# Causal self attention: zeros written by GpSimd over exponentials, in place of mask matmuls

### Which function is being tuned?

```python
attn = jnp.einsum('bnih,bjh->bnij', q, k)
causal = jnp.triu(jnp.ones((S, S), dtype=bool), 1)
attn = jnp.where(causal, -jnp.finfo(attn.dtype).max, attn)
attn = jax.nn.softmax(attn, axis=-1)
out = jnp.einsum('bnij,bjd->bind', attn, v)
out = out.reshape(B, S, N_HEADS * HEAD_DIM)
out = out @ w_proj.T + b_proj
```

### What does the change do?

The mask matmul after each diagonal block of the transposed scores goes. Once ScalarE has written a step's exponentials, GpSimd overwrites the part above the diagonal of each diagonal block with zeros, in place, and `attend` waits for these writes instead of for the exponentials. GpSimd's other operations of the unit are placed between the steps. The masks of the untransposed scores stay.

```diff
+        d_cut = Again(c_hi, EC * B)
...
+            def causal(u, i):
+                pool.wait_ge(d_exp, 10 * u + i + 1)
+                pool.nop(nofuse=True)
+                for bank, a, w, first in BLOCKS:
+                    if bank == i % 5:
+                        block = d_prob[:, i // 5, bank, first:first + P]
+                        last = nc.gpsimd.affine_select(out=block, in_=block, compare_op=ALU.is_ge, fill=0.0, base=0,
+                                                       pattern=[[1, P]], channel_multiplier=-1)
+                last.then_inc(d_cut.sem, 1)
+
             def unit(b, m):
-                final = isinstance(b, int) and b == B - 1
+                u, final = KC * b + m, isinstance(b, int) and b == B - 1
                 coming, keys_too = not (final and m >= 2), m == 1 and not final
                 cb, cm = next_unit(b, m, 2)
                 if coming:
                     begin(cb, cm + 1)
+                causal(u, 0)
+                if coming:
                     rotate(cb, cm + 1)
+                for i in range(1, 5):
+                    causal(u, i)
+                if coming:
                     low(cb, cm + 1)
+                causal(u, 5)
                 if keys_too:
                     begin(b + 1, 0)
-                if above(KC * b + m, 1):
+                causal(u, 6)
+                if above(u, 1):
                     low_out(*last_unit_of(b, m))
+                causal(u, 7)
                 if keys_too:
                     rotate(b + 1, 0)
+                causal(u, 8)
+                causal(u, 9)
...
             def scores_t(b, m, i):
...
-                        nc.tensor.matmul(banks[:, 4 + i % 2, first:first + n], d_ks[:, b % 2, h, bass.ts(j, P)],
-                                         d_qs[:, 4 * m + h, j * P:S], start=True, stop=False)
-                        last = nc.tensor.matmul(banks[:, 4 + i % 2, first:first + P], minus_inf[:, :], ident_bf[:, :],
-                                                start=False, stop=True)
+                        last = nc.tensor.matmul(banks[:, 4 + i % 2, first:first + n], d_ks[:, b % 2, h, bass.ts(j, P)],
+                                                d_qs[:, 4 * m + h, j * P:S], start=True, stop=True)
...
             def attend(u):
 
-                pe.wait_ge(d_exp, 10 * (u + 1))
+                pe.wait_ge(d_cut.sem, d_cut.past(10 * (u + 1)))
```

### What does the profiler show before the change?

One profiled execution on the slowest core, in us unless ns is written; L12 is line 12 of the kernel. 1 busy time (PEld: TensorE's weight loads), 2 busy tenths in 40 slices (PEclk: granted clock), 3 DMA queues, 4 the chain that ended last, 5 costly groups with the idle time before them and its releaser, 6 DMA issues.

```text
span 2397.4 us, 36613 instructions
## 1 busy us (share of the span) xinstructions
PE 1949.9 (81%) x12228; PEld 1018.5 (42%) x12228; DVE 1451.2 (61%) x2369; ACT 776.9 (32%) x1176; POOL 615.6 (26%) x432
## 2 busy tenths in 40 slices
PE   7996766589999966899995888888888588499980
PEld 3443433244344432555552333334343243367760
DVE  4567767764652373665655778888788644522217
ACT  3333344442233322544543222222222411412222
POOL 3100000049960013222211222222232000333323
PEclk9998898789999978999997999999999799599995
DMA  7212011213430000000010000000000213222225
GB/s 261 101 70 75 1 36 70 71 64 132 171 118 0 0 0 17 24 18 18 20 57 22 17 23 17 22 16 22 16 22 16 64 53 142 87 85 89 91 68 195
DMA packets 51587, 143.28 MB, mean 60 GB/s; under 512 B 8031, under 2 KB 15071, under 8 KB 47264
## 3 DMA queue, kind: packets, MB, share of 16 engines
q1 hardware_dynamic: 45248, 123.28, 14.9%
q0 software_dynamic: 6240, 18.62, 2.4%
HBM read 106.22 MB, written 31.20 MB: 57 GB/s over the span
## 4 chain that ended last, share of the span: by engine, by line
PE 50%; issue 24%; DVE 12%; POOL 6%; ACT 4%; DMA 2%; DVEq 1%; SPq 0%; POOLq 0%; ACTq 0%
PE banks L120 10%; PE banks L122 9%; PE banks L121 8%; POOL e_p L1649 5%; PE banks L892 4%; PE banks L894 4%; PE banks L1274 2%; PE banks L903 2%; PE banks L905 2%; DVE bn_raw L147 1%; PE banks L1240 1%; DVE d_nmax L1455 1%; PE banks L2190 1%; PE banks L214 1%; PE banks L1230 1%
## 5 line engine op out<-in xcount | busy, mean ns | idle before, releaser
L1649 POOL TENSOR_TENSOR e_p<-e_p,e_t 128x512 f32<-128x512 f32 x128 | 159.9, 1271 | 401.3 <-DVE e_t L1893 401.3
L892 PE MATMUL banks<-xT_hi,wc 128*128 (+1 forms) x512 | 194.7, 380 | 0.4 <-ACTq L944 0.4
L894 PE MATMUL banks<-xT_lo,wc 128*128 (+1 forms) x512 | 194.4, 380 | 0.0
L1887 DVE TENSOR_TENSOR e_p<-banks,e_cos 128x512 f32<-128x512 f32 x192 | 130.5, 680 | 50.5 <-PE banks L122 50.3
L120 PE MATMUL banks<-xgT,f_w 128*128 128x128 f16 x624 | 137.6, 227 | 0.7 <-issue 0.2
L122 PE MATMUL banks<-xgT,f_w 128*128 128x128 f16 x624 | 138.0, 227 | 0.0
L120 PE MATMUL banks<-eq_hi,ew_hi 128*128 128x512 f16 x256 | 98.2, 383 | 45.1 <-DVE e_t L1893 45.1
L121 PE MATMUL banks<-xgT,f_w 128*128 128x128 f16 x624 | 133.4, 220 | 0.0
L954 DVE SCALAR_TENSOR_TENSOR c_hid<-banks,tern,c_silu 128x512 f32<-128x512 f32 x64 | 48.4, 757 | 138.1 <-PE banks L894 138.0
L1893 DVE TENSOR_TENSOR e_t<-banks,e_sin 128x512 f32<-128x512 f32 x192 | 130.0, 677 | 0.0
L1455 DVE TENSOR_REDUCE d_nmax<-banks 128x1 f32<-128x384 f32 (+1 forms) x192 | 87.4, 502 | 49.0 <-PE banks L1242 48.9
(11 more groups left out here) (374 smaller groups left out, 5215.5 us busy)
## 6 DMA issues: line engine op xcount, KB each, us to landing
raw<-wc SPq DMA_DIRECT2D x24, 1024.0 KB, 4.8
e_raw<-we SPq DMA_DIRECT2D x48, 320.0 KB, 2.9
p_raw<-wf SPq DMA_DIRECT2D x16, 768.0 KB, 5.6
wsplit<-p_cut SPq DMA_DIRECT2D x16, 768.0 KB, 4.0
f_w<-wsplit SPq DMA_DIRECT2D x16, 768.0 KB, 6.3
f_back<-ybuf SPq DMA_DIRECT2D x8, 1024.0 KB, 13.0
xT_raw<-xT SPq DMA_DIRECT2D x4, 1024.0 KB, 16.5
wa_raw<-wa SPq DMA_DIRECT2D x4, 1024.0 KB, 10.4
```

Source lines behind the costliest of these rows:

```text
L892: nc.tensor.matmul(out, wc[:, KC * w + k, bass.ts(e, P)], xT_hi[:, k, bass.ts(b, S)], start=k == 0, stop=False)
L894: last = nc.tensor.matmul(out, wc[:, KC * w + k, bass.ts(e, P)], xT_lo[:, k, bass.ts(b, S)], start=False, stop=k == KC - 1)
L1649: nc.gpsimd.tensor_tensor(e_p[:, a, c, :], e_p[:, a, c, :], e_t2[:, c, :], ALU.add)\
L1887: nc.vector.tensor_tensor(e_p[:, a, c, :], banks[:, c, :], e_cos[:, c, :], ALU.mult).then_inc(e_rot, 1)
```

### What were the times without the change?

| | before |
|---|---|
| median of 3 runs | 2404.71 us (2395.38 to 2406.38) |
| profiled execution | 2399.27 us, span 2397.4 us |
| PE busy, whole span | 1949.9 us (81%) |
| DVE busy, whole span | 1451.2 us (61%) |
| ACT busy, whole span | 776.9 us (32%) |
| POOL busy, whole span | 615.6 us (26%) |
| 1100 to 1180 us of the span: PE, DVE, ACT, POOL busy | 75.98, 51.48, 37.71, 21.13 us |
| granted TensorE clock in that stretch | 0.98 |

### What was predicted before the run?

The prediction took VectorE's maxima, not TensorE, to pace the loop of scores. From 2404.7 us, minus 3 to 6 for masks, plus 6 to 12 for waits on selects, gave 2407 us, range 2392 to 2428.

### What happened to the run time?

Change in run time: +0.35%.

The change made the kernel slightly slower: 2407.04 us (median of 20 runs) against 2398.62 us for the kernel before, ratio 1.0035, interval 1.0025 to 1.0044. Taken again later beside another set of runs, it was 2405.42 us (10 runs) against 2398.47 us (22 runs), ratio 1.0030, interval 1.0021 to 1.0039. That is 7 to 8 us.

What follows compares the result with a forecast made beforehand.

Steps and rivals of the forecast that it cites:

- a small gain under a larger loss: Causal self attention: minus 3 to 6 us from removed masks, plus 6 to 12 us from units waiting on GpSimd.
- VectorE paces the loop of scores: Ten-step loop of scores: TensorE's weight loads sit idle 32.2 us, 22.6 us of it put down to VectorE's maxima.
- 3 to 6 us come back from the masks: Loop of scores: only masks of the first and some last steps come back, 0.2 to 0.4 us per unit.
- A select takes 0.3 to 0.4 us with its gaps: GpSimd: estimate for each of 256 added float32 selects, 5 to 6 us per unit.
- GpSimd ends near the start of the product, so units with a projection lose little: Units with a projection: selects should end near the product's start, 3.76 us after the projection's start, so little is lost.
- The first batch's four units and those with keys lose 1 to 2 us each, about six units, because the product waits for the last select: Units without a projection between or with two more GpSimd operations: 1 to 2 us lost in about six, 6 to 12 us.
- selects queue behind rotation and subtraction: GpSimd's queue: selects come after rotation and subtraction, and should end near the start of the product with the values.
- If a select took 0.5 us, 2435 us: GpSimd, slower case: every unit waits 2 us more and the time is near 2435 us; no chance of its own.

Runs made afterwards that it cites:

- selects into a spare tile: Changed kernel with mask matmuls put back and the 256 selects writing from a constant into a spare tile that nothing waits for; 2403.14 us, ratio 1.0008.
- masks and selects in place: Changed kernel with the mask matmuls put back, the product still waiting for the selects; 2403.94 us, ratio 1.0009.

### Why was the prediction right?

The measured 2407.04 us lie on the forecast of 2407 us, but that the two are so close is luck. The forecast started from 2404.7 us, the median of three runs; 20 runs of the kernel before gave 2398.62 us. It expected 2.3 us more than before (its own sum allows 0 to 9 us), and the change cost 8.4 us: a base that was 6 us too high made up for a loss that was 6 us too small. What held is the direction, a small gain under a larger loss.

Main cause of the slowdown: the selects stand in GpSimd's queue ahead of two subtractions on which transfers and TensorE wait, the low half of the coming queries and the low half of a finished sequence's output. Moving these two subtractions forward by a few selects, with nothing else altered, took the kernel from 2405.42 to 2401.15 us, beside 2398.47 us for the kernel before: 4.3 of the 7.0 us.

- "VectorE paces the loop of scores": right. With the masks gone, the weight loads of the untransposed scores sat idle 52.0 us in place of 32.2 us, and nearly all of the increase was put down to VectorE's maxima.
- "3 to 6 us come back from the masks": wrong, next to nothing came back. A kernel with the masks dropped and no selects took 2403.30 us beside 2401.43 us for the kernel before, interval of the ratio 0.9999 to 1.0019. Estimated at the mean granted clock of the kernel before, the difference is -0.2 us; in the traces, up to the second unit of the last sequence and with 1.7 us off for each stretch at half clock, the gain is 0.6 us, an estimate too. A mask held TensorE for 0.06 us. The Trainium skill, TensorE: Matmul & The Clock Gate, section "Wait — 56ns, not 53.3ns?", gives 55.6 ns from start to start for 128 columns at the full clock; the trace of the kernel before agrees, where a mask starts at 1110.20 and the next matmul at 1110.26. But in the sixth unit, one of those that gained most, the loop ended only 0.33 us earlier without its 16 masks, and half of that was lost right behind it, where TensorE waits for a maximum.
- "A select takes 0.3 to 0.4 us with its gaps": slightly high. It took 292 ns, and seven in a row took 1.76 us, 0.25 us each.
- "GpSimd ends near the start of the product, so units with a projection lose little": right for the product, wrong for the projection itself, as the next point tells. In the changed kernel's trace the last select ended 0.48 us or more before the product in every unit with a projection, with keys or without.
- "The first batch's four units and those with keys lose 1 to 2 us each, about six units, because the product waits for the last select": the sum, 6 to 12 us, fits the 7 to 8 us measured, the mechanism only a smaller part of it. The four units' product started 2.9 us later for the wait and was then 1.4 us shorter, so the wait cost some 1.5 us; the units with keys that have a projection lost nothing by it. The rest was lost where the prediction had not looked. It said that selects queue behind rotation and subtraction; what cost more was the reverse, the subtractions behind selects. In the first unit of each later sequence the projection started about 1 us late, 2.9 us in three units. And in every unit the low half of the queries started 2.94 us after the start of the rotation, where before it was 2.0 to 2.1 us, so their copies went out 0.9 us later; the next scores waited for the last of them in two units of either trace of the changed kernel (0.59 and 1.61 us in one, 0.43 and 1.82 us in the other). The longer wait, in the last sequence, isn't a loss that these traces show: from the start of the product ahead of it to the end of the next loop both traces took 14.1 us, while traces without it, which have a stretch at half clock there, took 14.7 to 15.4 us.
- "If a select took 0.5 us, 2435 us": not tested.

Two readings stay open. From the first transposed scores to the end of the last product the trace of the kernel before has 313.4 us and the second trace of the changed kernel 315.0 us. Up to the second unit of the last sequence the changed kernel is 4.8 us longer, once 1.7 us are taken off for a stretch at half clock before; behind it it is 1.5 us shorter. So the attention is about 3.3 us longer, an estimate from one trace each. The kernel's time, estimated at the same mean granted clock, is 5.9 us longer; the 2.6 us between them lie in no stretch that could be named, since what is ahead of and behind the attention differs by up to 4 us from trace to trace. And two kernels that keep the masks beside the selects took less than their attention suggests: with selects into a spare tile the attention up to that unit is 4.7 us longer, with masks and selects in place 5.5 us, and the kernels took 2403.14 and 2403.94 us beside 2401.43 us, at mean granted clocks of 0.921 and 0.923 against 0.9195. That the extra matmuls keep the clock up would fit, and that dropping the masks alone came with 0.917 too, but no run isolates it.

### What carries over to other kernels?

When work moves to an engine that seems to have time, its busy share (21 of 80 us here) says nothing of what stands behind the new operations in its queue: look up who waits for each operation that they delay, and put those ahead. And work taken from an engine that waits for another inside a loop is worth only what is left at the loop's end: 256 matmuls of 0.06 us were worth nothing that could be timed. Read the price of both from the stretch, since here single runs of one kernel spread over 10 us, most of it along with the granted clock.

### What was not expected of the hardware?

TensorE's clock fell from 2.4 to 1.2 GHz (granted 0.5) for single stretches inside the attention, none to three of them per trace, at the same few places: around 1025 and 1108 us, at the end of TensorE's matmuls of 32 columns for the values or within 1 us after it, around 1235 us, in a loop of the last sequence, and once at 1257 us. In the trace of the kernel before one lasted from 1106.23 to 1109.64 us; the way from a product to the next unit's scores took 7.11 us there, in place of 5.4 us in traces without it, so it cost 1.7 us. Which places had one differed from trace to trace: the trace of the kernel before had two, that of the selects into a spare tile none, that without masks three. Around 1235 us the rows go with something else: the four traces in which the scores just ahead had waited 0.9 us or more for the queries' transfers have none, the other four (0.3 us of such a wait at most) have one. What brings a stretch about is not shown. A trace of one run therefore can't be set against another by its span: the changed kernel's two traces had spans of 2405.4 and 2400.0 us.
